# Pieces of a Mamba and mixture-of-experts kernel moved to other units, and the B rows of neighbouring groups multiplied in pairs

### What is the reference?

```python
x = x + mamba(layernorm(x))
x = x + moe(layernorm(x))

def mamba(h):
    x, z = split(in_proj(h))                      # 512 channels each
    x = silu(causal_conv1d(x, 4 taps))
    for r in (1, 2):
        dt, B, C = split(x_proj_r(x))             # ranks 16, 16, 16
        delta = softplus(dt_proj_r(dt) + bias_r)
        state = exp(delta * A_r) * state + delta * x * B     # 512 channels x 16 states, a scan over time
        y_r = sum_n(state * C) + D_r * x
    return out_proj((y_1 - y_2) * silu(z))

def moe(v):                                       # v is rms-normed and weighted here, and added back after
    for e in range(8):
        out += combine[:, e] * (gelu(v @ W1[e].T + b1[e]) @ W2[e].T + b2[e])
```

### What was edited?

The tables put several pieces into other units: the z projection to units 3 and 4 (from 4 and 6), its Silu to 6 (from 8), the first normalisation to 0 and its transposes to 10, the x projection to 11, 12, 15 and 16, and three of the delta projections to 7, 14 and 15. Within a unit TensorE and ScalarE now take the delta projection first, and z, the transposes and x after the expert's piece. The spread B row of the last unit of a group and that of the first unit of the next group, which lie in two different row groups of TensorE (32 rows each), are now both multiplied in the second unit of a group, back to back; before, each was multiplied two units before its use. The bank of the second is then taken one unit earlier than before. GpSimd's wait for the B rows in SBUF moves to the first unit that it computes itself.

```diff
--- before.py
+++ after.py
@@ -53,15 +53,15 @@
 
 
 GATED_AT, LAG = 2, 2
-OUT_AT, Z_AT = (2, 3), (4, 6)
+OUT_AT, Z_AT = (2, 3), (3, 4)
 LN2_AT, YBAR_AT, T_AT, LOGITS_AT, TOP_AT, COMB_AT, ACC_AT, CT_AT, B2_AT = 4, 6, 7, 8, 9, 10, 10, 11, 12
-ZSILU_AT = 8
+ZSILU_AT = 6
 FFN_AT = 8
-LN_AT, XLN_AT, HN_AT = 1, 3, 9
-X_AT = (11, 13, 14, 15)
+LN_AT, XLN_AT, HN_AT = 0, 3, 10
+X_AT = (11, 12, 15, 16)
 LOAD_AT = 15
 SILU_AT, XP_AT = 18, 19
-DT_AT = {2: (1, 0), 4: (1, 1), 10: (2, 0), 13: (2, 1), 16: (3, 0), 22: (3, 1), 26: (0, 0), 30: (0, 1)}
+DT_AT = {2: (1, 0), 7: (1, 1), 10: (2, 0), 14: (2, 1), 15: (3, 0), 22: (3, 1), 26: (0, 0), 30: (0, 1)}
 SCAN0 = NG * UG
 NSUM0 = RING
 CARRIED = FFN_AT // UE
@@ -88,14 +88,12 @@
 def unit_uses(un):
 
     uses = []
-    if (un + 2) % UNITS in ON_DVE:
-        uses += [("bt", (un + 2) % UNITS)]
+    if un % UG == 1:
+        uses += [("bt", (un + n) % UNITS) for n in (2, 3)]
+    if un in DT_AT:
+        uses += [("dt", *DT_AT[un])]
     if un in OUT_AT:
         uses += [("out", OUT_AT.index(un))]
-    if un in Z_AT:
-        uses += [("z", 2 * Z_AT.index(un) + i) for i in range(2)]
-    if un == HN_AT:
-        uses += [("hn", k) for k in range(KD)]
     if un == T_AT:
         uses += [("t", k) for k in range(KD)]
     if un == LOGITS_AT:
@@ -105,10 +103,12 @@
     if un == B2_AT:
         uses += [("b2", s) for s in range(2)]
     uses += ffn_uses(un)
+    if un in Z_AT:
+        uses += [("z", 2 * Z_AT.index(un) + i) for i in range(2)]
+    if un == HN_AT:
+        uses += [("hn", k) for k in range(KD)]
     if un in X_AT:
         uses += [("x", X_AT.index(un))]
-    if un in DT_AT:
-        uses += [("dt", *DT_AT[un])]
     if un == XP_AT:
         uses += [("xp",)]
     return uses
@@ -135,7 +135,9 @@
 
 def freed_about(un, name):
 
-    return {"bt": un + 1.3, "out": un + 1.9, "w2": un + 1.7, "b2": un + 2, "x": un + 1.7, "dt": un + 2.2,
+    if name[0] == "bt":
+        return (name[1] - 1) % UNITS + 0.3
+    return {"out": un + 1.9, "w2": un + 1.7, "b2": un + 2, "x": un + 1.7, "dt": un + 2.2,
             "lg": un + 1.3}.get(name[0], un + 1.2)
 
 
@@ -534,17 +536,16 @@
                     ph = loop_phase(c)
                     for un in range(UNITS):
                         pu = UNITS * k + un
-                        if (un + 2) % UNITS in ON_DVE:
-                            bt_pe((un + 2) % UNITS, k if un + 2 < UNITS else 1 - k, ph)
+                        if un % UG == 1:
+                            for n in (2, 3):
+                                bt_pe((un + n) % UNITS, k if un + n < UNITS else 1 - k, ph)
+                        if un in DT_AT:
+                            q, br = DT_AT[un]
+                            dt_pe(q, br, k if q else 1 - k, ph)
                         if un >= LAG:
                             nsum(cc, pu - LAG)
                         if un in OUT_AT:
                             out_pe(c, (OUT_AT.index(un),), ph)
-                        if un in Z_AT:
-                            b = 2 * Z_AT.index(un)
-                            z_pe((b, b + 1), ph)
-                        if un == HN_AT:
-                            hn_pe(c + 1, ph)
                         if un == T_AT:
                             t_pe(c, ph)
                         if un == LOGITS_AT:
@@ -554,11 +555,13 @@
                         if un == B2_AT:
                             b2_pe(ph)
                         ffn_pe(c if un >= FFN_AT else c - 1, un, ph)
+                        if un in Z_AT:
+                            b = 2 * Z_AT.index(un)
+                            z_pe((b, b + 1), ph)
+                        if un == HN_AT:
+                            hn_pe(c + 1, ph)
                         if un in X_AT:
                             x_pe((X_AT.index(un),), ph)
-                        if un in DT_AT:
-                            q, br = DT_AT[un]
-                            dt_pe(q, br, k if q else 1 - k, ph)
                         if un == XP_AT:
                             xp_pe(c + 1, 1 - k, ph)
                     for lag in range(LAG, 0, -1):
@@ -741,35 +744,35 @@
                         if un - 1 in DT_AT:
                             q, br = DT_AT[un - 1]
                             delta_act(NB * (c if q else c + 1), q, br, ph)
+                        if un in DT_AT:
+                            q, br = DT_AT[un]
+                            n = NB * (c if q else c + 1) + q
+                            dt_act(q, br, ph, chain, (rep_in[br], 16 * N4 * N4 * n))
                         if un == XLN_AT:
                             xln_act(c + 1)
                         if un == YBAR_AT:
                             ybar_act(c)
-                        if un in Z_AT:
-                            b = 2 * Z_AT.index(un)
-                            z_act((b, b + 1), ph)
-                        if un == HN_AT:
-                            hn_act(ph)
+                        if un == T_AT:
+                            t_act(ph)
                         if un == TOP_AT:
                             gate_act(c)
                         if un == ACC_AT:
                             acc_act(c)
-                        if un == T_AT:
-                            t_act(ph)
                         if un == CT_AT:
                             ct_act(c, ph)
                         ffn_act(un, ph)
+                        if un in Z_AT:
+                            b = 2 * Z_AT.index(un)
+                            z_act((b, b + 1), ph)
                         if un == ZSILU_AT:
                             zsilu_act(ph)
-                        if un == SILU_AT:
-                            silu_act(1 - k, ph)
+                        if un == HN_AT:
+                            hn_act(ph)
                         if un in X_AT:
                             b = X_AT.index(un)
                             x_act(c + 1, 1 - k, b, ph, chain, *([ph.freed(("x", b - 2))] if b >= 2 else []))
-                        if un in DT_AT:
-                            q, br = DT_AT[un]
-                            n = NB * (c if q else c + 1) + q
-                            dt_act(q, br, ph, chain, (rep_in[br], 16 * N4 * N4 * n))
+                        if un == SILU_AT:
+                            silu_act(1 - k, ph)
                         if un == XP_AT:
                             xp_act(1 - k, ph)
                     assert chain.n == ACT_STEPS, chain.n
@@ -1033,7 +1036,7 @@
                 k, un = divmod(pu, UNITS)
                 c = 2 * cc + k
                 _, br, ng = place(un)
-                if un < UQ and ng == 0:
+                if un == next(n for n in ON_POOL if place(n)[1] == br):
                     pool.wait_ge(b_in[br], 16 * N4 * (c + 1))
                 rep_ready(pool, c, un)
                 ring_free(pool, cc, pu)
```

### What does the profiler show before the change?

One profiled execution on the slowest core, in us unless ns is written; L12 is line 12 of the kernel. 1 busy time (PEld: TensorE's weight loads), 2 busy tenths in 40 slices (PEclk: granted clock), 3 DMA queues, 4 the chain that ended last, 5 costly groups with the idle time before them and its releaser, 6 DMA issues.

```text
span 4618.6 us, 54757 instructions
## 1 busy us (share of the span) xinstructions
PE 3859.4 (84%) x13450; PEld 1909.7 (41%) x13450; DVE 3776.3 (82%) x4143; ACT 3095.4 (67%) x4810; POOL 3482.4 (75%) x1644
## 2 busy tenths in 40 slices
PE   4888887888888888888888888887888888888877
PEld 2344443433434343444434344343434434343444
DVE  5898988989888888989889898888889888898810
ACT  4677767677677766767676676777667676766733
POOL 3788787878778787887879787787878878787800
PEclk8989898888889888889889888898888889898889
DMA  5444453544445354444535344453544445354411
GB/s 125 112 121 110 109 134 99 134 106 125 104 113 133 102 130 108 122 111 108 134 97 138 104 123 105 114 133 102 128 107 125 109 110 133 98 136 106 120 39 52
DMA packets 210634, 521.90 MB, mean 113 GB/s; under 512 B 45914, under 2 KB 73186, under 8 KB 210116
## 3 DMA queue, kind: packets, MB, share of 16 engines
q1 hardware_dynamic: 210244, 517.63, 44.2%
HBM read 235.26 MB, written 11.67 MB: 53 GB/s over the span
## 4 chain that ended last, share of the span: by engine, by line
PE 40%; DVE 20%; issue 17%; ACT 12%; POOL 4%; SPq 4%; DMA 2%; DVEq 1%; ACTq 0%; POOLq 0%
PE bank L466 13%; PE bank L475 13%; DVE ring L845 11%; PE ybank L441 4%; SPq L1161 4%; POOL ring L1053 3%; PE bank L487 3%; PE bank L413 2%; DVE bank L807 2%; ACT g L689 2%; DVE acc L873 2%; DVE ring L828 2%; PE bank L430 2%; DVE bank L818 1%; PE bank L451 1%
## 5 line engine op out<-in xcount | busy, mean ns | idle before, releaser
L1053 POOL TENSOR_TENSOR ring<-ring,BC 128x1024 f32<-128x1024 f32 x1024 | 2216.4, 2180 | 787.0 <-DVE ring L845 786.7
L845 DVE TENSOR_TENSOR_SCAN ring<-dA,h,ring 128x512 f32<-128x512 f32 x2048 | 2479.1, 1265 | 330.4 <-ACT dA L679 310.4
L679 ACT ACTIVATE dA<-rep,Asc 128x512 f32<-128x512 f32 x2051 | 1366.0, 685 | 799.7 <-DVE ring L845 757.0
L466 PE MATMUL bank<-tT,w1b 128*128 128x512 f32 x2208 | 1159.1, 670 | 210.4 <-ACT g L689 88.4
L475 PE MATMUL bank<-w2b,g 128*128 128x256 f32 x4288 | 1142.2, 427 | 161.2 <-ACT g L694 70.8
L1041 POOL TENSOR_TENSOR ring<-rep,BC 128x2048 f32<-128x2048 f32 x257 | 1164.3, 4531 | 86.6 <-DMA rep<-dd 56.2
L475 PEld LDWEIGHTS bank<-w2b,g 128*128 128x128 f32 x4288 | 910.8, 217 | 495.5 <-issue 304.4
L466 PEld LDWEIGHTS bank<-tT,w1b 128*128 128x128 f32 x2208 | 442.8, 212 | 896.4 <-issue 736.2
L441 PE MATMUL ybank<-ring,sel 128*32 128x512 f32 x4096 | 639.1, 662 | 149.7 <-DVE zs L854 111.4
L828 DVE TENSOR_TENSOR ring<-rep,bank 128x2048 f32<-128x2048 f32 x257 | 582.0, 2264 | 26.5 <-DMA rep<-dd 21.3
L689 ACT ACTIVATE g<-bank,b 128x512 f32<-128x512 f32 x536 | 355.0, 683 | 295.3 <-PE bank L466 292.6
(11 more groups left out here) (117 smaller groups left out, 2354.4 us busy)
## 6 DMA issues: line engine op xcount, KB each, us to landing
rep<-dd SPq DMA_DIRECT2D x2064, 128.0 KB, 2.3
w1b<-in_w SPq DMA_DIRECT2D x138, 512.0 KB, 3.5
w2b<-in_w SPq DMA_DIRECT2D x138, 512.0 KB, 3.5
BC<-bc_rows SPq DMA_DIRECT2D x268, 256.0 KB, 7.3
xln<-in_x SPq DMA_DIRECT2D x18, 512.0 KB, 5.5
out<-acc SPq DMA_DIRECT2D x18, 512.0 KB, 4.3
x<-in_x SPq DMA_DIRECT2D x17, 512.0 KB, 6.4
bc_rows<-dbl SPq DMA_DIRECT2D x17, 128.0 KB, 2.3
```

The source lines that it names most:

```text
L466: ins = pe.matmul(ps[:, :], w1b[:, k, tok(hb)], tT[:, k, :], start=(k == 0), stop=(k == KD - 1))
L679: act.activation(dA[DA_BANK[i]][:, :], rep[:, un // UG % 2, jj, 0, :], ACT.Exp, scale=Asc[:, a:a + 1]).then_inc(dA_done, 1)
L845: dve.tensor_tensor_scan(s, dA[DA_BANK[i]][:, :], s, h[:, k, i:i + 1], ALU.mult, ALU.add).then_inc(scan_done, 1)
L1053: pool.tensor_tensor(products(pu, 2 * half, 2), states(pu, 2 * half, 2), row, ALU.mult).then_inc(hc_done, 1)
```

### What were the times without the change?

| what | value |
|---|---|
| median of 3 runs | 4627.38 us (4619.75 to 4628.57) |
| profiled execution, its own time | 4620.44 us |
| its span in the trace | 4618.6 us |
| TensorE busy | 3859.4 us (84%) |
| VectorE busy | 3776.3 us (82%) |
| GpSimd busy | 3482.4 us (75%) |
| ScalarE busy | 3095.4 us (67%) |

### Faster or slower?

Slower: a run takes 1.4% more time than it did.

The changed kernel took 4689.39 us (4684.88 to 4693.75), where the kernel before took 4625.73 us in the same series. The ratio is 1.0137, with a 95% interval from 1.0125 to 1.0149: slower by 64 us. The profiled execution's span is 4690.5 us against 4618.6 us.

The account below looks back on a forecast made before the run. No single engine was taken to bound the kernel; the chain of waits was 40% TensorE, 20% VectorE, 12% ScalarE, 17% issue. Terms: 4627 - 23 - 40 + 13 = 4577 us, range 4510 to 4640 us.

Parts of the forecast that it names:

- pairing the B rows: Spread B rows on TensorE: pairs save 156 us of busy time, about half of the line's 46 us on the chain, 23 us.
- the reordering: Pieces moved between units: half of the 4.94 us VectorE lacks in one window comes back, 2.5 us a chunk, 40 us.
- the 13 us for the early bank and unit 3: Loss set against the gains: a bank taken a unit earlier and a fuller unit 3, together 13 us.
- 3 us a chunk: Slower case: longer B bank hold and unit 3 make TensorE wait this much more, pairs hidden: 4675 us; slower 0.19.
- That two row groups overlap: TensorE's B rows: if two row groups overlap, each of the 128 pairs costs one product, 1.22 us.
- the 156 us that I gave for all pairs: TensorE's busy time lost if each of the 128 pairs costs one product: 128 x 1.22 us.
- the window with the Silu of z and the transposes: Window of 18 us with VectorE busy 10.60 against a mean of 15.54; half the lack returning gives 2.5 us a chunk.
- Starting softplus early: Part of the reordering's 40 us: the change starts softplus early; no size of its own given.
- The claim on the convolutions: Part of the reordering's 40 us: convolutions move from units where VectorE also makes a B product to units without one.
- The pile in unit 3: Unit 3 now holds an output half, z and an expert's quarter; 13 us lost together with the earlier bank.

### Why was the prediction wrong?

It forecast 4577 us, 50 us faster than the 4627 us that it started from, by three terms: 23 us gained by pairing the B rows, 40 us gained by the reordering, 13 us lost to an early bank and to the pile of work in unit 3. Measured were 4689 us, 64 us slower.

- **Main cause.** Multiplying the second B row together with the first, at the head of the group's second unit, takes a bank of PSUM ahead of the expert's first products of that unit. With the pairing undone and everything else changed, the kernel took 4566.74 us; with it 4689.39 us. That is 123 us lost (115 by the ratios to the kernel before). With the second row moved behind the expert's piece it took 4576.19 us, so 113 of the 123 us hang on who comes first. One pair alone, the row of unit 16, costs 54 us: with it back in its old unit the kernel took 4634.93 us. In the trace this row waits 2.84 us for VectorE's convolution to leave its bank; the state sums, the expert's products, ScalarE's Gelu and then its exponentials come later, and VectorE's scan, which waited 1.41 us without the pairing, waits 5.07 us. Of the 8.1 us that the pairing costs in a chunk, this is 3.7 us. Another 1.5 us stand in unit 26, where no row waits, but the expert's first product gets a bank that ScalarE still reads. In unit 12 it is 1.6 us: there TensorE's full clock, which held through unit 11 in 11 of 14 chunks without the pairing, did so in 1 of 14.
- **The step that failed** is the 13 us for the early bank and unit 3. For the two together, 3 us a chunk were named as the way to a slower kernel, at 4675 us with the pairs' gain hidden. The early second row cost 7 to 8 us a chunk, net of that gain. The risk was seen, but its size and its mechanism were wrong. I counted a bank held longer: with the row behind the expert's piece the bank is held as early, and the kernel took 4576.19 us. What costs is the row's place. In the eight units of a chunk that need two B rows and two expert products, these four claim all four banks, and TensorE takes its list in order, so a row that nobody needs for two units gets in ahead of the products that ScalarE needs now. The diff and the old table of banks would have shown it: it moves a row without urgency ahead of `ffn_pe`.
- **That two row groups overlap** was right. A pair takes 1.13 us in the changed kernel where a row alone takes 1.12 us. The Trainium skill, "TensorE: Matmul & The Clock Gate", Part 3 (Packing small matmuls), says that small products in different row groups run concurrently. The trace agrees. The B rows' busy time fell by 92 us (312.3 to 219.9 us), of which the pairs gave 69 (with the reordering alone it was 288.9 us), not the 156 us that I gave for all pairs. Not every pair is back to back: in the trace 55 of the 128 pairs take 1.1 us, 53 take 1.6 to 2.1 us, and in 20 the second row stands apart. How much of the gain shortens the kernel was not seen net, since the early bank comes with it; but with the state sums put between the two rows the kernel took 4756.29 us, 67 us more, for 66 us more in this line.
- **The reordering** was forecast at 40 us and measured at 60 us (4566.74 against 4626.64 us; 52 by the ratio, 39 to 65). That the sizes are near is in part luck. In the window with the Silu of z and the transposes, units 8 to 10 are 3.7 us shorter a chunk, where 2.5 us were forecast. But units 12 to 17 together are 4.3 us longer, which is more than that. The gain of the trace stands in units 0 to 7 (1.6 us a chunk) and 18 to 31 (3.1 us), which the forecast didn't count. Starting softplus early also works: VectorE's wait for it fell from 157.6 to 12.7 us. The claim on the convolutions was wrong: their wait for ScalarE rose from 87.5 to 180.7 us. No run moved the convolutions alone, so their share was read from the traces.
- **The pile in unit 3** did not show: with the reordering alone this unit takes 7.43 us, against 10.23 us before, by the starts of VectorE's scans.

Open remain how the 113 us divide between the order in the queue and the choice of the bank, since one edit changed both; why the low clock of TensorE moved into unit 11 with the pairs, which cost 1.35 to 1.6 us a chunk in unit 12 with seven or eight pairs and 0.49 us with the second rows behind the expert's piece; and the 0.8 us of unit 30.

### What carries over to other kernels?

Two small products in different row groups can cost one (1.13 us against 1.12 us here), but making one of them earlier is a move in its own right: look at what it takes from the pieces that it now stands ahead of. On an engine that works in order, with few shared buffers, give the free buffer first to the piece whose reader feeds the longest chain, and put early work without urgency last in its unit. When a change has a part that saves work and a part that moves work, time them apart: here one was worth 60 us and the other cost 123 us.

### What did the runs show of the hardware?

The second B row of one pair waits 2.84 us for its bank in each of the 16 chunks, and this idle time of TensorE cost more than itself. Windows of 2 us of the changed kernel around one such wait (window, length, busy time of PE, PEld, DVE, ACT and POOL, granted clock of TensorE, DMA share, GB/s):

```profile
1018.00:1020.00 2.00, 1.61 (x4) 0.29 (x2) 0.00 (x0) 1.37 (x4) 0.42 (x1) 1.00 0.00 0
1020.00:1022.00 2.00, 0.00 (x0) 0.00 (x0) 1.86 (x3) 1.25 (x3) 0.00 (x0) 0.90 0.00 0
1022.00:1024.00 2.00, 1.55 (x2) 0.49 (x2) 2.00 (x3) 0.37 (x1) 0.00 (x0) 0.50 0.00 0
1024.00:1026.00 2.00, 2.00 (x9) 0.20 (x8) 1.94 (x3) 1.13 (x3) 1.15 (x1) 0.50 0.00 0
1026.00:1028.00 2.00, 2.00 (x6) 0.84 (x3) 1.79 (x1) 0.00 (x0) 1.02 (x1) 0.50 0.00 0
1028.00:1030.00 2.00, 2.00 (x5) 0.89 (x4) 2.00 (x3) 0.63 (x1) 0.00 (x0) 0.89 0.00 0
```

After the idle stretch the granted clock was 0.50, 1.2 GHz instead of 2.4. The B row then took 2.07 us instead of 1.12 and the state sums 1.94 instead of 1.07. By these durations that is 1.8 us of the 3.7 us that unit 14 lost in this chunk; no run has the wait without the fall of the clock. With the reordering alone TensorE idled 1.84 us in the same place of the same chunk, and its clock stayed at 1.00:

```profile
988.00:990.00 2.00, 0.61 (x8) 0.00 (x0) 1.86 (x3) 1.25 (x3) 0.00 (x0) 1.00 0.00 0
990.00:992.00 2.00, 1.55 (x4) 0.68 (x4) 2.00 (x3) 0.38 (x1) 0.00 (x0) 1.00 0.00 0
```

The length of the idle time doesn't decide this by itself. With the state sums put between the two rows TensorE also idled 1.84 us in this place. There the granted clock was 1.00 from 1026 to 1028 us, 0.72 in the next 2 us and 0.50 in the 2 us after them, and the row took 2.07 us:

```profile
1029.13 2.07 PE L453 MATMUL bank<-dbl,bsel 32*128 32x512 f32 x2 [1.84 <-DVE u L814]
```

Over 14 chunks, units 13 and 14 of the changed kernel have 12.0 us a chunk at the lower clock, and 6.0 us with the reordering alone. In the whole trace the mean granted clock is 0.884 against 0.902, which makes about 1090 us against 890 us at the lower one (an estimate from these means and the two spans). That goes with TensorE being busy 66.6 us longer with the pairs (3880.3 against 3813.7 us) though they save 69 us on the B rows' line (288.9 to 219.9 us): the expert's first products are busy 1203.8 us instead of 1163.0, its second products 1158.4 instead of 1144.0, and the state sums 626.4 instead of 609.7. The 69 us are also not all TensorE's time, since with the reordering alone some B rows ran beside a delta projection, again in two row groups: counted as one, B rows and delta projections fall from 393.7 to 363.4 us, by 30 us.
